# Output projection of the second attention: from float32 products to three float16 products, and the turned maxima rounded on VectorE

### Which function is being tuned?

```python
x = x + 0.5 * int8_ffn(layernorm(x))
x = x + attention0(layernorm(x))          # 16 heads of width 8, rope, causal
x = x + 0.5 * int8_ffn(layernorm(x))
x = x + 0.5 * gated_ffn(layernorm(x))     # hidden 384, silu
x = x + attention1(layernorm(x))          # 16 heads of width 64, causal
x = x + 0.5 * gated_ffn(layernorm(x))

def attention1(x, w_q, w_k, w_v, w_o):    # w_q, w_k, w_v drawn, then times 8; w_o times 8
    q = einsum('ntc,hdc->nhtd', x, w_q)
    k = einsum('ntc,hdc->nhtd', x, w_k)
    v = einsum('ntc,hdc->nhtd', x, w_v)
    a = einsum('nhtd,nhsd->nhts', q, k) / sqrt(64)
    a = softmax(where(mask, -inf, a))
    y = einsum('nhts,nhsd->nthd', a, v).reshape(n, t, 16 * 64)
    return y @ w_o                        # (1024 x 1024) @ (1024 x 128), per batch
```

### What does the change do?

The output projection's weight, w_o, is scaled by a power of two and split into two float16 parts, as those of queries, keys and values were before. A finished pair is normalised in place by GpSimd, copied as its high part by ScalarE, and subtracted to a low part by VectorE, two pairs later, at fixed chunks (5 and 7, or 3 and 4 in the last pair). Each float32 product of the steps O becomes three float16 products. The scales are taken out where the result is added to X, and no longer at the value projection's copy. For the turned maxima VectorE now makes both parts, where ScalarE made the high one. The chunk buffers are 7 instead of 8, and ORDER is another string throughout, with one more step h.

```diff
-CHUNK_BUFS = 8
+CHUNK_BUFS = 7
 KEPT_AT = 1
 REC_AT, NORM_AT, SAVE_AT = 8, 1, 1
+Y_HIGH_AT, Y_LOW_AT = (5, 3), (7, 4)
+SCALED = 2, 4
...
-        "T": [("turn", p, None, "AV") for p in range(PAIRS)],
+        "T": [("turn", p, None, "V") for p in range(PAIRS)],
...
-              + [("wsplit", n, None, "") for n in range(3)] + middle_steps(0) + middle_steps(1) + gated_steps(5, 0)),
+              + [("wsplit", n, None, "") for n in range(4)] + middle_steps(0) + middle_steps(1) + gated_steps(5, 0)),
...
-    "ammmmmmmmmammmmmmmmmmmtammheehemehwemmhweemememwemewmemwmmwememhemehmemwthehawmheewehmewmegemewmemme"
...
+    "hhammmmmmhmmmmmmmmmamammmmmtememeeemhemmwmmwehemwemwmememwememewmeeheemwtmhmwhememwmheewemamewehmege"
...
+        wo1_16 = sb("wo1_16", [P, 2, NP, P], F16)
+        more_buf = sb("more_buf", [P, 1024])
...
-        w_raw = [rec_b[:], XT1[:, 0], XT1[:, 1]]
+        w_raw = [rec_b[:], XT1[:, 0], XT1[:, 1], wo1_s[:].rearrange("p n c -> p (n c)")]
+        w_parts = [[wqkv1[:, n, w] for w in range(2)] for n in range(3)] + [
+            [wo1_16[:, w].rearrange("p n c -> p (n c)") for w in range(2)]]
...
-        YT = big[:, 0:8192].rearrange("p (n s) -> p n s", n=NP)
-        chunk_buf = [by_head(at) for at in buf[0:6] + [late_buf[:, r] for r in range(2)]]
+        Y16 = big[:, 0:8192].bitcast(F16).rearrange("p (w n s) -> p w n s", w=2, n=NP)
+        chunk_buf = [by_head(at) for at in buf[0:6] + [more_buf[:]]]
...
                 if kind == "turn":
-                    for w, (seen, e) in enumerate(((slot_act, "A"), (slot_dve, "V"))):
-                        sp.wait_ge(seen, READS[e][n])
+                    sp.wait_ge(slot_dve, READS["V"][n])
+                    for w in range(2):
                         sp.dma_start(SQ[key % 2][32 * w:P:D1, :], sht[w][:, key % 2]).then_inc(shift_set, 16)
...
             def norm_pair(p):
                 pool.wait_ge(acc1_saved, p + 1)
                 pool.wait_ge(rec_in, 32 * (p + 1))
-                if p == 0:
-                    pool.wait_ge(slot_filled, filled("gkq", G - 1, None))
-                if p >= NP:
-                    pool.wait_ge(slot_filled, filled("wo", 0, (0, NP, WO_PARTS - 1)))
-                g.tensor_tensor(YT[:, p % NP], y_raw[p % 2], rec_b[:], ALU.mult).then_inc(normed, 1)
+                g.tensor_tensor(y_raw[p % 2], y_raw[p % 2], rec_b[:], ALU.mult).then_inc(normed, 1)
...
                 if kind == "wsplit":
                     pool.wait_ge(w_high, key + 1)
                     link(g.tensor_scalar(w_raw[key], w_raw[key], qk_scale[1][:, key:key + 1], None, ALU.mult))
-                    g.tensor_tensor(wqkv1[:, key, 1], w_raw[key], wqkv1[:, key, 0], ALU.subtract).then_inc(w_split, 1)
+                    g.tensor_tensor(w_parts[key][1], w_raw[key], w_parts[key][0], ALU.subtract).then_inc(w_split, 1)
...
             def save_y(p):
                 act.wait_ge(pv1, CH * (p + 1))
                 if p >= 2:
-                    act.wait_ge(normed, p - 1)
+                    act.wait_ge(y_low, p - 1)
                 a.activation(y_raw[p % 2], banks(6, 2), ACT.Copy).then_inc(acc1_saved, 1)
...
                         act.wait_ge(w_in, 16 * W_LOADS)
-                        for k in range(3):
-                            if k == 2:
-                                act.wait_ge(wmax_ready, 2)
+                        act.wait_ge(wo1_in, 16)
+                        for k in range(4):
+                            if k >= 2:
+                                act.wait_ge(wmax_ready, k)
                             a.activation(ffn_h[:, k % 2], w_raw[k], ACT.Square,
...
                 if kind == "pv":
-                    copy_whole(n, in_banks(V1s[:, key % SETS]), ACT.Copy, v_by)
-                if kind == "turn":
-                    act.wait_ge(slot_filled, SLOT_NO[n] + 1)
-                    a.activation(sht[0][:, key % 2], slot[0][0:2 * T, 0:P], ACT.Copy,
-                                 scale=1.0 / SHIFT_TOP).then_inc(slot_act, 1)
+                    copy_whole(n, in_banks(V1s[:, key % SETS]))
                 if kind == "exp":
...
+                    if place_of(key, arg) == Y_HIGH_AT[key == LAST] and key >= 2:
+                        done = key - 2
+                        act.wait_ge(normed, done + 1)
+                        if done == 0:
+                            act.wait_ge(slot_filled, filled("gkq", G - 1, None))
+                        if done >= NP:
+                            act.wait_ge(slot_filled, filled("wo", 0, (0, NP, WO_PARTS - 1)))
+                        a.activation(Y16[:, 0, done % NP], y_raw[done % 2], ACT.Copy).then_inc(y_high, 1)
...
                 if kind == "lsum":
                     act.wait_ge(sums_in, 16 * (key - 1))
-                    copy_out(n, sums_s[key % 2][:, 256 * arg:256 * arg + 256], slot[0][:, 0:256])
+                    act.wait_ge(slot_filled, SLOT_NO[n] + 1)
+                    a.activation(sums_s[key % 2][:, 256 * arg:256 * arg + 256], slot[0][:, 0:256], ACT.Copy,
+                                 scale=y_by).then_inc(slot_act, 1)
                 if kind == "lwo" and key == LAST:
...
                 if kind == "turn":
-                    dve.wait_ge(slot_act, READS["A"][n])
+                    dve.wait_ge(slot_filled, SLOT_NO[n] + 1)
+                    link(v.tensor_scalar(sht[0][:, key % 2], slot[0][0:2 * T, 0:P], 1.0 / SHIFT_TOP, None, ALU.mult))
                     v.scalar_tensor_tensor(sht[1][:, key % 2], slot[0][0:2 * T, 0:P], 1.0 / SHIFT_TOP,
                                            sht[0][:, key % 2], ALU.mult, ALU.subtract).then_inc(slot_dve, 1)
...
-                    v.tensor_tensor(at, slot[0][:, 0:2 * P].rearrange("p (t c) -> p t c", t=2), at,
-                                    ALU.add).then_inc(slot_dve, 1)
+                    v.scalar_tensor_tensor(at, slot[0][:, 0:2 * P].rearrange("p (t c) -> p t c", t=2), y_back[:, 0:1], at,
+                                           ALU.mult, ALU.add).then_inc(slot_dve, 1)
...
+                if kind == "exp" and place_of(key, arg) == Y_LOW_AT[key == LAST] and key >= 2:
+                    done = key - 2
+                    dve.wait_ge(y_high, done + 1)
+                    v.tensor_tensor(Y16[:, 1, done % NP], y_raw[done % 2], Y16[:, 0, done % NP], ALU.subtract).then_inc(y_low, 1)
...
                 if kind == "wo":
                     first, last, k = arg
-                    pe.wait_ge(normed, key * NP + last)
-                    pe.wait_ge(wo1_in, 16)
+                    pe.wait_ge(y_low, key * NP + last)
+                    pe.wait_ge(w_split, 4)
                     for m in range(first, last):
                         for t in range(2):
-                            ins = te.matmul(slot[0][:, tile(t)], YT[:, m, tile(2 * k + t)], wo1_s[:, m],
-                                            start=m == first and t == 0, stop=m == last - 1, skip_group_check=True)
+                            for part, (ww, yy) in enumerate(PARTS):
+                                ins = te.matmul(slot[0][:, tile(t)], Y16[:, yy, m, tile(2 * k + t)], wo1_16[:, ww, m],
+                                                start=(m, t, part) == (first, 0, 0), stop=(m, part) == (last - 1, 2),
+                                                skip_group_check=True)
                 if kind == "lsum":
                     if key == LAST:
...
```

More of the change, by code:

```diff
@@ L209, in streams @@
         "h": (first_steps(1) + [("scale", 1, None, "V")]
-              + [("wsplit", n, None, "") for n in range(3)] + middle_steps(0) + middle_steps(1) + gated_steps(5, 0)),
+              + [("wsplit", n, None, "") for n in range(4)] + middle_steps(0) + middle_steps(1) + gated_steps(5, 0)),
     }
 ORDER = (
-    "ammmmmmmmmammmmmmmmmmmtammheehemehwemmhweemememwemewmemwmmwememhemehmemwthehawmheewehmewmegemewmemme"
-    "wmemwmmhmemewemhmmeweehmtmwmemwmhhhhmhmememwmeemewemgemhehmhwemhwmeehwemamewememtemwemememwmemwemwem"
@@ L217 @@
[L217 to L225, removed]
+    "hhammmmmmhmmmmmmmmmamammmmmtememeeemhemmwmmwehemwemwmememwememewmeeheemwtmhmwhememwmheewemamewehmege"
+    "mwemwmemwmhmmmhmeemewehemtemmwemwhmhhhmhmememwhemewmegeemwhmhemewmhemwmeaeewmtememwmeememwemwmemwmee"
@@ new lines @@
+    "emahewemwememewemewemmemwhemmtwwhemgemememwhemmwemgewmmhhamhheewehmewehmmewehemwmmhewememtwemememwme"
+    "amhemhhwemwemeeehmwememwmemwemwememheheewwmehtehhhhhhhwhhhwehmemgemhemwemeehwemwememewmemwemwememewm"
+    "mhhewmmQKQtVVMegeeMweMeweMeweMeweMeweMeweMeweeMgeewTKKQwwMMgEEEMWWMEEMWMMhMEEMEEMQKhTWhhWWWMEhMhhWWM"
+    "EMWSMEEEMWMEEMEEMMWWMMTWQhMWWMEMWWMEEMVhVhhVKWWWTSMEhEEMWMEEEEMWMMMWWWWMEEEEMQKhMWWWMEMWWSTMEMWMEEEh"
+    "hMWWWEhMKQhWWMEEMhEhVSTMEMWEEEEMWWWMMMWhWWMEhKQhhWWMhhEEMEhTSMEEhMWhWEMMWWMEEMWWWMEEEMVhWWEQKVSTEEMM"
@@ L226 @@
+    "WWMEEEMWWMMMWWWMEEMEEESTQKWWWMMWWMEEEEMWMMMWWWMEEMEQVKVWWSTEMEEMWWMEEMEMWWWWWMEEEEEMWWMEEMQOKOSTMMWW"
+    "WEMMWWMMVQVKOOMMWWEMESThhEEMEEMEEEEMWWMMVhKQhWWWMMMWWWWEMEEEMSTMEEWWMEEEMKhWWWWMMMhWWWMEEMEhQVhhhWWT"
```

(29 more changed lines are left out.)

### What did one profiled run look like?

The page is one execution under the profiler, slowest core; times in us unless marked ns, Lnnn a source line. Parts: engine busy times, 40 slices in busy tenths (PEclk is TensorE's granted clock), DMA queues, the critical chain, the costliest instruction groups (busy, mean ns, idle before and its releaser), DMA issues.

```text
span 765.1 us, 21672 instructions
## 1 busy us (share of the span) xinstructions
PE 702.7 (92%) x9399; PEld 423.5 (55%) x9399; DVE 539.6 (71%) x773; ACT 434.0 (57%) x542; POOL 484.1 (63%) x385
## 2 busy tenths in 40 slices
PE   2768988898888899999999999999999999999997
PEld 1523535445444463666655575655777655666674
DVE  7598897989988985786777566757345776552286
ACT  2325576988777769545555654564725456646311
POOL 6824455405854400389999899957758796989910
PEclk9855799999999999999999999999999999999999
DMA  8000000000000000001011101100010101111000
GB/s 282 2 1 2 3 2 3 2 4 3 3 2 3 2 3 2 2 3 30 3 29 30 30 3 30 31 20 13 30 30 2 31 3 30 30 30 30 2 29 27
DMA packets 13013, 15.66 MB, mean 20 GB/s; under 512 B 3000, under 2 KB 10488, under 8 KB 12920
## 3 DMA queue, kind: packets, MB, share of 16 engines
q1 hardware_dynamic: 12344, 13.96, 6.3%
q10 hardware_dynamic: 576, 0.33, 0.1%
HBM read 12.74 MB, written 1.16 MB: 18 GB/s over the span
## 4 chain that ended last, share of the span: by engine, by line
PE 60%; DVE 14%; POOL 13%; ACT 7%; issue 5%; DMA 0%; POOLq 0%; ACTq 0%; DVEq 0%
PE ps L1330 15%; PE ps L1279 12%; DVE big L1130 8%; ACT Pr L740 6%; POOL V0s L723 6%; PE ps L1249 5%; PE ps L1496 5%; PE ps L1309 5%; POOL acts L723 4%; PE ps L1535 3%; PE ps L1503 3%; PE ps L1445 2%; PE ps L1340 1%; PE ps L1453 1%; PE ps L1465 1%
## 5 line engine op out<-in xcount | busy, mean ns | idle before, releaser
L740 ACT ACTIVATE Pr<-ps 128x1024 f32<-128x1024 f32 (+1 forms) x249 | 225.4, 955 | 102.9 <-PE ps L1330 43.0
L1161 DVE TENSOR_REDUCE mxb<-ps 128x8 f32<-128x1024 f32 x145 | 172.4, 1212 | 78.4 <-PE ps L1330 47.1
L1130 DVE TENSOR_REDUCE big<-ps 128x8 f32<-128x1024 f32 (+1 forms) x163 | 170.6, 1093 | 22.0 <-PE ps L1309 14.9
L723 POOL TENSOR_TENSOR V0s<-V0s,Pr 128x1024 f32<-128x1024 f32 x58 | 136.7, 2356 | 76.5 <-ACT Pr L740 48.7
L1330 PE MATMUL ps<-big 64*128 64x128 f16 (+2 forms) x2560 | 168.0, 259 | 0.4 <-ACT Pr L740 0.2
L1309 PE MATMUL ps<-big 32*128 32x128 f16 (+2 forms) x1280 | 102.5, 279 | 29.8 <-DVE big L1130 15.7
L1330 PEld LDWEIGHTS ps<-big 64*128 64x128 f16 x2560 | 93.0, 94 | 61.0 <-issue 20.3
L1309 PEld LDWEIGHTS ps<-big 32*128 32x128 f16 x1280 | 43.3, 96 | 103.0 <-ACT Pr L740 39.8
L1279 PE MATMUL ps<-Pr,V1s 128*64 128x128 f32 (+2 forms) x732 | 81.7, 365 | 0.0
L1249 PE MATMUL ps<-Pr,V0s 128*18 128x128 f32 (+2 forms) x1280 | 80.5, 376 | 0.7 <-ACT Pr L747 0.7
L723 POOL TENSOR_TENSOR acts<-acts,Pr 128x1024 f32<-128x1024 f32 x26 | 61.3, 2358 | 9.3 <-PE ps L1279 5.9
(11 more groups left out here) (252 smaller groups left out, 1029.0 us busy)
## 6 DMA issues: line engine op xcount, KB each, us to landing
rec_b<-scratch_dram SPq DMA_DIRECT2D x28, 256.0 KB, 3.9
X<-in_x_dram SPq DMA_DIRECT2D x2, 256.0 KB, 3.5
big<-in_pick_rows_dram SPq DMA_DIRECT2D x2, 256.0 KB, 3.2
X<-in_x_dram SPq DMA_DIRECT2D x1, 512.0 KB, 5.2
rec_b<-in_w_q_dram SPq DMA_DIRECT2D x1, 512.0 KB, 5.7
XT<-in_w_k_dram SPq DMA_DIRECT2D x1, 512.0 KB, 6.5
XT<-in_w_v_dram SPq DMA_DIRECT2D x1, 512.0 KB, 7.3
wo_s<-in_w_o_dram SPq DMA_DIRECT2D x1, 512.0 KB, 8.1
```

The lines of the kernel that those rows point to most:

```text
L723: g.tensor_tensor(dst, dst, src, ALU.add).then_inc(summed, 1)
L740: ins = a.activation(dst[:, part], src, func, scale=scale)
L1130: ins = v.tensor_reduce(maxima_of(mall[:, r, 2 * u:2 * u + 2][:, part], i), block_view(src, i), AX.X, ALU.max, negate=True)
L1161: ins = v.tensor_reduce(maxima_of(mxb[:, r][:, part], arg), block_view(src, arg), AX.X, ALU.max, negate=True)
```

### How fast was the old version?

| | before |
|---|---|
| median of three runs | 767.06 us |
| profiled execution, its own time | 767.2 us |
| span of its profile | 765.1 us |
| mean granted TensorE clock | 0.962 |
| TensorE busy (matmuls) | 702.7 us, 92% |
| VectorE busy | 539.6 us, 71% |
| GpSimd busy | 484.1 us, 63% |
| ScalarE busy | 434.0 us, 57% |

### What happened to the run time?

About level: a run takes 0.37% less time than it did.

Over 20 runs each the kernel went from 769.59 us to 767.09 us, a ratio of 0.9963 with a 95% interval of 0.9951 to 0.9974, so about 2.8 us by the ratio and 2.5 by the medians, where 5.4 were forecast. The first three runs of before (766.93 to 768.41 us) were from the low end of its times, which reach 772.05. The profile shown of before is such a low one too, 767.2 us, and that of after took 767.49 us, so the gain does not show in the two spans.

What follows compares the result with a forecast made beforehand. The prediction took TensorE's instructions to set the time in the second attention, with work on other engines free if nobody waits. Its sum was 767 - 5.4 = 761.6 us; it predicted 761.5, 754 to 768 in 8 of 10 cases.

Steps and rivals of the forecast that it cites:

- the new VectorE work is about 1.2 us each and costs nothing: Second attention: 14 VectorE subtractions of 128x1024, about 1.2 us each, 17 us in all, free while they keep nobody waiting.
- TensorE is full, and the products' time goes to the end: Output projection: 336 float16 products, 20.7 us, replace 26.7 us on busy TensorE; 5.4 of 6.0 us saved count.
- ScalarE's copies are free: Second attention: 14 added ScalarE copies of 128x1024, about 1.0 us each, 14 us in all, counted as costing nothing.
- the turned maxima give nothing: ScalarE loses 15 copies, 3.8 us, and VectorE its 21.8 us of idling for them; off the path, counted as nothing.
- nothing in the first attention: Longer weight preparation, about 1 us on ScalarE and two GpSimd passes, plus reordering: counted 0, with 4 us either way.
- The way to the other side: ScalarE waits for GpSimd's normalised pair, exponentials queued behind: 14 waits of 0.7 us, 10 us, giving 771.5; chance of slower 0.15.
- The start of the sum: The time of the kernel before, taken as 767 us, from which the 5.4 us gain was subtracted.
- the forecast range: Whole kernel: 754 to 768 us in 8 of 10 cases, around 761.5 us.

### Why the gain was half of the forecast

The stretch from the last save of the first attention to the end, at a clock of 1.00 except where noted, puts the runs side by side:

| kernel | median us | stretch us |
|---|---|---|
| before | 769.59 | 456.3 |
| before, with only the turned maxima moved | 768.41 | 456.6 |
| after | 767.09 | 454.5 |
| after, projection's products in float32 again | 773.26 | 460.4 |
| after, subtractions cut to 8 columns | 763.70 | 451.5 |
| after, a reduction of 1024 columns instead | 764.32 | 451.5 |
| after, copies and subtractions cut | 763.63 | 451.5 |
| after, in the old string (clock 0.98) | 799.47 | 476.7 |

**The main cause.** The cheaper products gave about 6 us and VectorE's new subtractions took about 3 of them back, because each one takes turns with GpSimd's instructions. With the products in float32 again, and all else kept, the kernel took 773.26 us, 6.2 over the changed kernel's 767.09. With the subtractions cut to 8 columns it took 763.70, 3.4 under it (2.0 by the two ratios to before). Together that is -6.2 + 3.4 = -2.8 us, near the measured gain of 2.5 us by the medians and 2.8 by the ratio.

**The step that failed: the new VectorE work is about 1.2 us each and costs nothing.** The size was taken from a subtraction with one input in PSUM (1,184 ns in the mean of two sizes, at most 1,226). The new one has both inputs in SBUF, and it takes turns with GpSimd, which was busy 348 of the 456 us of this stretch before and 358 of 454.5 after. It took 2.28 us in the mean and up to 3.37, and in 12 of the 14 cases the next GpSimd addition took 3.1 or 3.2 us instead of 2.36. The Trainium skill, page "SBUF — State Buffer", section "SBUF: two separate sides", says that a VectorE instruction with two SBUF inputs and a GpSimd instruction reading SBUF take an exclusive lock on a shared pair of ports for the whole instruction. The traces here agree for the additions: a subtraction that began 0.08 us after the start of a GpSimd addition ended 1.09 us after that addition's end, and with 8 columns only, 11 of 14 ended 0.02 to 0.03 us after an addition's end. One case does not fit: beside a GpSimd instruction of 8 columns and two SBUF inputs that took 1.67 us, a full subtraction took 1.25 us and a cut one 0.19. With a reduction of the same 1024 columns in its place, one input only, VectorE took 1.21 us, GpSimd's additions stayed at or under 2.38, and the stretch fell to 451.5 us, the same as with 8 columns. So the 3 us are the price of what came on top of 1.2 us each. The 1.2 us themselves cost little, but that they cost nothing is not shown: the cut subtractions held VectorE for 1.18 us in the mean too, and all of the change but its products cost 4.1 us in the stretch, of which 1.1 is left for them and for everything else. Whether VectorE's or GpSimd's delay weighs more stays open; TensorE's waits point to VectorE, whose late reading of the row maxima was 2.2 us of them, and 0.7 with the subtractions cut or replaced.

**Nearly right: TensorE is full, and the products' time goes to the end.** Forecast were 20.7 us for the new products instead of 26.7, and 5.4 of the 6.0 us were to reach the end. Measured were 19.9 us, 6.8 less, and 5.9 of them in the stretch.

**Right as far as tested: ScalarE's copies are free.** With the subtractions cut, the stretch was 451.5 us with the copies whole and with the copies cut. Beside the full subtractions they were not tested.

**Right: the turned maxima give nothing.** With only them moved to VectorE in the kernel before, VectorE's 21.8 us of waiting for ScalarE went away, 14.8 us of waiting for TensorE came in their place, and the stretch was 456.6 against 456.3 us.

**Right within its allowance: nothing in the first attention.** Two profiles of the old first attention ended it at 308.8 and 313.3 us, and five of the new one between 309.4 and 311.8. The forecast of 0 with 4 us either way holds as far as these few profiles tell; the single pair, 308.8 and 311.2, would have misled.

**The way to the other side, ScalarE waiting in its order for GpSimd's normalised pair, exists, and the new string keeps it short.** It was priced at 10 us. In the new string ScalarE waits 3.3 us for it. The same operations in the old string waited 15.8 us there, and VectorE 37.1 us for the high parts against 13.5; that kernel took 799.47 us. Which part of its loss these waits make up is not shown: its first attention was 10 us longer as well, and its granted clock lower.

**What stays open.** In the stretch, -5.9 for the products and +3.0 for the subtractions make -2.9, and the measured difference is -1.8. About 1.1 us is left for the rest of the change, such as the other places in the string and the chunk buffer fewer; no run tells them apart. By whole medians 0.3 us is left and by the ratios to before 1.8, so its size is uncertain too. It does not look like waiting: TensorE's idle time in the stretch was 8.3 us before and 8.4 with the subtractions cut, so what is left lies in TensorE's busy time. The start of the sum also matters: 767.06 us was a low sample of a kernel whose median is 769.59, so the measured 767.09 us lay in the forecast range while the gain was half of the one forecast.

### What carries over to other kernels?

Before moving elementwise work to VectorE beside a busy GpSimd, look where its inputs lie: price an instruction with two SBUF inputs at its own time plus the rest of the GpSimd instruction beside it, and add to GpSimd's time as well (0.8 us for each 1.2 us here). Or give one of the inputs a place in PSUM: the projections' subtraction of the same size stayed at or under 1.226 us. Where one engine is full, a saving on it counts nearly whole (5.9 of 6.8 us here), but the work handed to the others counts by which queue it delays, not by their mean busy share. And a change of who does what in a kernel with a fixed order is judged together with its order: the same operations were 32 us apart in two strings.

### What was not expected of the hardware?

- A VectorE subtraction of 8 columns with both inputs in SBUF took 154 ns where it met the end of a GpSimd addition and 1,196 ns in the median of 14: the wait lasts until the addition ends and does not depend on the size of the instruction that waits.
- A reduction of 1024 float32 columns in SBUF took 1,196 to 1,221 ns in all 14 cases, most of them beside the same additions, untouched by them.
- The same subtraction with both inputs in SBUF was not held up beside a GpSimd instruction of 8 columns that took 1.67 us: it took 1.25 us in full and 0.19 us with 8 columns.
- The same first attention took 308.8 us in one profile and 313.3 in another, with a granted clock of 1.00 and 0.93 from 250 to 300 us.
